# Two-layer graph-attention and mixture-of-experts kernel on eight cores: the opening rearranged (weight fold, biases, variance, order of two DVE steps)

## What was changed

Another order and another division of the opening's work.

- The difference of the weights to their last column is taken on ACT (with the sign turned, the last column as the bias operand); the column of ones in the normalised x becomes minus one, and the scale of `v` gets a minus sign, which gives the same products.
- The three biases are loaded straight into their columns of `folded`, one value per partition, in place of three rows turned by PE and copied by DVE.
- Variance plus epsilon is made on DVE after each group's statistics; POOL makes the negated mean and the shift for groups 0 and 2 only.
- One of four `keep_clock_pe` matmuls (products whose result nobody reads) between the first two turns of x goes.
- On DVE the low half of `t` is made before its half of the first mask.

```diff
-        bias_row = sb("bias_row", [1, 3, D])
+        w_last = sb("w_last", [P, 3])
...
-        def first_rstd_gp(gp, k):
-            g, n = RSTD_STEPS[k], RSTD_STEPS[k + 1] - RSTD_STEPS[k]
-            mine = slice(GROUP * g, GROUP * (g + n))
-            gp.wait_ge(post.aggregated, GROUP * (g + n))
-            gp.tensor_scalar(first["var"][:, mine], first["mv"][:, mine, 1], EPS, None, ALU.add)\
-              .then_inc(post.var_done, n)
-            gp.tensor_scalar(first["neg"][:, mine], first["mv"][:, mine, 0], -1.0, None, ALU.mult)\
-              .then_inc(first_neg, n)
-            gp.wait_ge(post.var_done, g + n)
-            gp.tensor_tensor(first["rstd"][:, mine], first["var"][:, mine], minus_half[:, 0:GROUP * n], ALU.pow)\
-              .then_inc(post.rstd_done, n)
-            gp.wait_ge(post.rstd_done, g + n)
-            gp.wait_ge(first_neg, g + n)
-            gp.tensor_tensor(first["shift"][:, mine], first["neg"][:, mine], first["rstd"][:, mine], ALU.mult)\
-              .then_inc(first_shift, n)
+        def first_var_dve(dve, g):
+            mine = slice(GROUP * g, GROUP * (g + 1))
+            dve.wait_ge(post.aggregated, GROUP * (g + 1))
+            dve.tensor_scalar(first["var"][:, mine], first["mv"][:, mine, 1], EPS, None, ALU.add).then_inc(post.var_done, 1)
+
+        def first_rstd_gp(gp, g):
+            mine = slice(GROUP * g, GROUP * (g + 1))
+            on_act = g % 2 == 0
+            if on_act:
+                gp.wait_ge(post.aggregated, GROUP * (g + 1))
+                gp.tensor_scalar(first["neg"][:, mine], first["mv"][:, mine, 0], -1.0, None, ALU.mult)\
+                  .then_inc(first_neg, 1)
+            gp.wait_ge(post.var_done, g + 1)
+            gp.tensor_tensor(first["rstd"][:, mine], first["var"][:, mine], minus_half[:, 0:GROUP], ALU.pow)\
+              .then_inc(post.rstd_done, 1)
+            if on_act:
+                gp.wait_ge(post.rstd_done, g + 1)
+                gp.wait_ge(first_neg, g // 2 + 1)
+                gp.tensor_tensor(first["shift"][:, mine], first["neg"][:, mine], first["rstd"][:, mine], ALU.mult)\
+                  .then_inc(first_shift, 1)
...
             keep_clock_pe(pe, 0, 6)
-            pe.wait_ge(qkv_b_loaded, 48)
+
+        def fold_act(act):
+            act.wait_ge(w_turned, 1)
+            act.activation(w_last[:, :], bank[W_BANK][:, ONE:3 * D:D], ACT.Copy).then_inc(w_folded, 1)
+            act.wait_ge(w_folded, 1)
             for w in range(3):
-                mm = pe.matmul(bank[V_BANK][:, 2 * D + w:2 * D + w + 1], bias_row[0:1, w, :], ident[0:1, 0:1],
-                               start=True, stop=True)
-            mm.then_inc(bias_turned, 1)
-
-        def fold_dve(dve):
-            dve.wait_ge(w_turned, 1)
-            for w in range(3):
-                dve.tensor_scalar(folded[:, w, 0:ONE], bank[W_BANK][:, w * D:w * D + ONE],
-                                  bank[W_BANK][:, w * D + ONE:(w + 1) * D], None, ALU.subtract).then_inc(w_folded, 1)
-
-        def fold_bias_dve(dve):
-            dve.wait_ge(bias_turned, 1)
-            dve.tensor_copy(folded[:, :, ONE], bank[V_BANK][:, 2 * D:2 * D + 3]).then_inc(w_folded, 1)
+                act.activation(folded[:, w, 0:ONE], bank[W_BANK][:, w * D:w * D + ONE], ACT.Identity,
+                               bias=w_last[:, w:w + 1], scale=-1.0).then_inc(w_folded, 1)
 
         def join_pe(pe):
             pe.wait_ge(w_folded, 4)
+            pe.wait_ge(qkv_b_loaded, 48)
...
-            act.activation(v16[:, GROUP * g:GROUP * (g + 1), 0, :], tiles_of(V_BANKS[g]), ACT.Copy, scale=1.0 / WSCALE)\
+            act.activation(v16[:, GROUP * g:GROUP * (g + 1), 0, :], tiles_of(V_BANKS[g]), ACT.Copy, scale=-1.0 / WSCALE)\
...
-            dve.scalar_tensor_tensor(v16[:, mine, 1, :], tiles_of(V_BANKS[g]), 1.0 / WSCALE, v16[:, mine, 0, :],
+            dve.scalar_tensor_tensor(v16[:, mine, 1, :], tiles_of(V_BANKS[g]), -1.0 / WSCALE, v16[:, mine, 0, :],
...
-                gp.memset(b[:, :, ONE:D], 1.0).then_inc(consts_made, 1)
+                gp.memset(b[:, :, ONE:D], -1.0).then_inc(consts_made, 1)
...
-            for w, b in enumerate((a["bq"].rearrange("e o -> o e"), a["bk"].rearrange("e o -> o e"),
-                                   a["bv"].rearrange("(o e) -> o e", o=1))):
-                act.dma_start(bias_row[:, w, :], b).then_inc(qkv_b_loaded, 16)
+            for w, b in enumerate((a["bq"], a["bk"], a["bv"].rearrange("(e o) -> e o", o=1))):
+                act.dma_start(folded[:, w, ONE:D], b, allow_slow_non_contiguous=True).then_inc(qkv_b_loaded, 16)
+            fold_act(act)
             first_centre_act(act, 0)
...
             first_turn_pe(pe, 0)
-            keep_clock_pe(pe, 0, 4)
+            keep_clock_pe(pe, 0, 3)
             first_turn_pe(pe, 1)
...
-            first_stats_dve(dve, 0)
-            first_stats_dve(dve, 1)
-            fold_dve(dve)
-            first_stats_dve(dve, 2)
-            fold_bias_dve(dve)
-            first_stats_dve(dve, 3)
+            for g in range(GROUPS):
+                first_stats_dve(dve, g)
+                first_var_dve(dve, g)
             first_centre_dve(dve, 1)
             split_dve(dve, early_splits[:1], 0)
             first_lo_dve(dve, 0)
             first_centre_dve(dve, 3)
             first_lo_dve(dve, 1)
+            t_dve(dve, 0)
             mask_dve(dve, at[0], 0, 0)
-            t_dve(dve, 0)
             first_lo_dve(dve, 2)
             first_lo_dve(dve, 3)
             attention_dve(dve)
```

More of the change, by code:

```diff
@@ L132, in two_layer_graph_moe @@
         w_turned, w_folded, w_joined = sem("w_turned"), sem("w_folded"), sem("w_joined")
-        bias_turned = sem("bias_turned")
         w1a_loaded, g_loaded, w2a_loaded = sem("w1a_loaded"), sem("g_loaded"), sem("w2a_loaded")
@@ L303, in two_layer_graph_moe @@
-        RSTD_STEPS = (0, 1, 2, 3, 4)
+        def first_var_dve(dve, g):
[17 more added lines that the diff above has]
+                  .then_inc(first_shift, 1)
@@ L304, in two_layer_graph_moe @@
         TURN_BANK = (4, 5, 2, 3)
         def first_centre_act(act, g):
-            act.wait_ge(first_shift, g + 1)
+            act.wait_ge(first_shift, g // 2 + 1)
             if g >= 2:
@@ L1644, in _ @@
             gp.wait_ge(consts_made, 6 + EXPERTS)
-            for k in range(len(RSTD_STEPS) - 1):
-                first_rstd_gp(gp, k)
+            for g in range(GROUPS):
+                first_rstd_gp(gp, g)
             A = at[0]
```

## The computation

```python
def _layernorm(x, axis=-1, eps=1e-05):
    m = jnp.mean(x, axis=axis, keepdims=True)
    v = jnp.var(x, axis=axis, keepdims=True)
    return (x - m) / jnp.sqrt(v + eps)

def _L0_gnn_ref(x, adj, Wq, bq, Wk, bk, Wv, bv):       # x 2048x128, adj 2048x2048
    q = x @ Wq.T + bq
    k = x @ Wk.T + bk
    v = x @ Wv.T + bv
    scores = q @ k.T / jnp.sqrt(jnp.asarray(d, q.dtype))
    scores = jnp.where(adj > 0, scores, neg)
    att = jax.nn.softmax(scores, axis=-1) @ v
    return jax.nn.elu(att)

def reference(x, adj, ...):
    x = x + _L0_gnn_ref(_layernorm(x), adj, ...)
    x = x + _L0_ffn_ref(_layernorm(x), ...)            # 8 experts, top 2, gelu
    x = x + _L1_gnn_ref(_layernorm(x), adj, ...)       # second graph attention
    x = x + _L1_ffn_ref(_layernorm(x), ...)            # 8 experts, top 2, relu
    return x
```

## The kernel as it stood

| | us |
|---|---|
| median of 3 runs | 255.32 (255.31 to 255.81) |
| the profiled execution, its own time | 255.13 |
| its span on the slowest core (core 5) | 253.3 |
| spans of all cores | 252.5 to 253.3 |
| busy on that core: PE / DVE / ACT / POOL | 232.3 / 196.7 / 153.3 / 124.5 |
| opening, up to the first scores matmul (L487) | 17.53 |
| last masked maximum of the attention loop (L508) starts | 126.9 |

### Its profile

How to read it: one execution, slowest core, us unless ns; L and a number is a source line. 1 busy time by engine, 2 the same in 40 slices (tenths; PEclk the granted TensorE clock), 3 DMA queues, 4 the chain that set the end, 5 groups by cost and what they waited for, 6 DMA issues and landing times. The chain is left out here.

```text
span 253.3 us, 4876 instructions; the slowest of 8 cores (252.5 to 253.3 us)
## 1 busy us (share of the span) xinstructions
PE 232.3 (92%) x1575; PEld 158.4 (63%) x1575; DVE 196.7 (78%) x622; ACT 153.3 (61%) x266; POOL 124.5 (49%) x180
## 2 busy tenths in 40 slices
PE   1979779999999998999998999999999989898895
PEld 1646447787777776777777744444545433796694
DVE  1988999888989899998977449889389667647643
ACT  2455676567676775868666775644646737762451
POOL 2799999766566899566001431463654160301100
PEclk9999999999999999999999999999999999999999
DMA  5895665464441434680000000000000000000000
GB/s 157 244 291 172 232 203 176 166 250 170 164 148 53 177 126 166 219 282 1 3 0 0 4 0 0 0 3 1 4 0 0 1 3 0 1 3 0 0 3 21
DMA packets 6814, 21.79 MB, mean 86 GB/s; under 512 B 1499, under 2 KB 4230, under 8 KB 4486
## 3 DMA queue, kind: packets, MB, share of 16 engines
q1 hardware_dynamic: 6640, 21.29, 24.8%
q10 hardware_dynamic: 150, 0.20, 0.3%
HBM read 21.35 MB, written 0.13 MB: 85 GB/s over the span
## 5 line engine op out<-in xcount | busy, mean ns | idle before, releaser
L462 POOL TENSOR_SCALAR mask_slot<-slotA 128x256 bf16<-128x256 int32 x56 | 64.5, 1152 | 21.2 <-DVE mx L508 18.1
L549 ACT ACTIVATE pT<-bank 128x512 f16<-128x512 f32 x64 | 38.0, 598 | 30.3 <-PE bank L531 30.0
L571 PE MATMUL bank<-pT,v 128*128 128x256 f16 x384 | 51.4, 273 | 0.0
L544 DVE TENSOR_TENSOR pT<-bank,pT 128x512 f16<-128x512 f32 x64 | 42.8, 685 | 9.0 <-ACT pT L549 8.1
L487 PE MATMUL bank<-xT,tT 128*128 128x512 f16 x192 | 44.1, 379 | 0.5 <-DVE tT L400 0.5
L531 PE MATMUL bank<-ident,z 128*128 128x128 f32 x256 | 38.4, 274 | 4.5 <-DVE pT L544 3.7
L571 PEld LDWEIGHTS bank<-pT,v 128*128 128x128 f16 x384 | 37.4, 98 | 3.8
L531 PEld LDWEIGHTS bank<-ident,z 128*128 128x128 f32 x256 | 29.7, 141 | 10.5 <-issue 5.7
L508 DVE CUSTOM_DVE_ANT_0 z<-bank,mask_slot 128x512 f32<-128x512 f32 x56 | 35.2, 683 | 0.6
L846 PE MATMUL bank<-hid_ring,w2a 128*128 128x512 f32 x64 | 33.7, 610 | 0.8 <-DVE hid_ring L836 0.6
L822 ACT ACTIVATE hid_ring<-bank,b1a 128x512 f32<-128x512 f32 x32 | 21.9, 688 | 17.5 <-PE bank L815 17.1
(11 more groups left out here) (220 smaller groups left out, 362.2 us busy)
## 6 DMA issues: line engine op xcount, KB each, us to landing
slotA<-in_adj SPq DMA_DIRECT2D x16, 1024.0 KB, 6.3
x<-in_x SPq DMA_DIRECT2D x4, 256.0 KB, 5.5
w1b_raw<-in_w1b SPq DMA_DIRECT2D x1, 1024.0 KB, 10.2
w2b<-in_w2b SPq DMA_DIRECT2D x1, 1024.0 KB, 12.1
raw<-in_w1a SPq DMA_DIRECT2D x1, 512.0 KB, 8.1
w2a<-in_w2a SPq DMA_DIRECT2D x1, 512.0 KB, 7.1
raw<-in_wqkv ACTq DMA_DIRECT2D x1, 192.0 KB, 4.6
out<-x SPq DMA_DIRECT2D x1, 128.0 KB, 1.9
```

The lines of the kernel that those rows point to most:

```text
L462: return eng.tensor_scalar(mask_of(n)[:, cols], adj_slot[:, n % ADJ_RING, cols], 0.0, MASKED, ALU.is_le, ALU.mult)
L544: eng.tensor_tensor(pT16[:, u // 2, keys, 1, rows], src, pT16[:, u // 2, keys, 0, rows], ALU.subtract).then_inc(A.s[f"spilled{q % 2}"], 1)
L549: eng.activation(pT16[:, u // 2, keys, 0, rows], src, ACT.Copy).then_inc(A.s["spilled_hi"], 1)
L571: mm = pe.matmul(bank[6 + w][:, 0:PAIR * P], v16[:, j, s, :], pT16[:, w, j, t, :], start=j == 0 and n == 0, stop=j == TILES - 1 and n == 2)
```

## Measured

Change in run time: +0.28%.

The changed kernel took 256.34 us (median of 12 runs, 254.88 to 257.02), the kernel before 255.40 us beside it. The ratio is 1.0028 with a 95% interval of 1.0014 to 1.0041: slower by 0.28%, where 254.6 us and a gain were forecast.

The account below looks back on a forecast made before the run. The prediction took POOL's second mask, released by the adjacency tile's landing, to bound the gain: 0.86 us for POOL, 0.1 off for the bias columns, so 255.3 less 0.75 is 254.6 us, between 253.8 and 255.6.

Parts of the forecast that it names:

- That the rest of DVE's gain turns into a harmless longer wait at POOL's second mask: At 24.55 us DVE waits 0.81 us for POOL; DVE gains 1.4 us, POOL 0.86, the rest becomes a longer wait.
- That a fixed time for the masks is right: POOL's second mask, eight pieces from 14.69 us, can start once the adjacency tile lands at 13.83; POOL gains 0.86 us.
- The forecast gain: Over the whole kernel: 0.75 us off 255.3, giving 254.6 us.
- The 0.1 us for the bias columns: 384 transfers of 4 bytes while x and the adjacency are loading take 0.1 us off the gain.
- The first masked maximum at 17.2 us: In the opening: DVE centres group 3 near 12.8 us and reaches its first maximum near 17.2, 1.4 us earlier.
- The rival that was named: First adjacency tile 1.5 us or more late, or PE's products slow into the first scores: about 255.9 us; slower, chance 0.13.

Follow-up runs that it names:

- second trace of the changed kernel: The changed kernel run again, unaltered, to trace its eight cores a second time; 257.85 us in this one execution.
- first trace: The profiled execution of the changed kernel, the quickest of its 12 runs; 254.88 us.

## Review

### Why the prediction was wrong

**The main cause.** On some of the eight cores PE now idles longer near 25 us, its granted clock falls to 1.2 GHz for 3.4 us or more, the score products behind run slower, and the slowest core sets the time. Eight unread products put into that idle time, with all else of the change kept, took the time from 256.34 us (ratio to the kernel before 1.0028) to 255.32 us (0.9986). In two traces of the changed kernel, three of sixteen cores show the half clock there. The worst idled 2.82 us, its twelve score products took 4.79 us in place of 2.75, and it ended at 256.0 us while the other seven ended at 252.1 to 253.7. It is 3.1 us behind the average core of before: its first maximum is 1.0 us earlier, DVE's wait for the late first mask adds 1.4 to 1.5 us, and the two steps at half clock behind it (second to third tile, third to fourth) add 0.7 and 2.0 us. In the trace of the kernel before all eight cores idle 1.62 or 1.63 us there, and none has the half clock.

**That the rest of DVE's gain turns into a harmless longer wait at POOL's second mask: this step failed.** The prediction saw rightly that POOL's masks hang on the adjacency tile and that DVE, being early, waits for them, and it took off only what POOL gains. But it followed DVE and POOL alone, and priced at nothing what PE does meanwhile. PE waits for DVE's low halves behind that mask. On eight of the sixteen cores traced it idles 2.0 to 2.8 us there in place of 1.62, though DVE's own wait for the second mask stays at 0.83 or 0.84 us (before 0.81), and three of these eight lost the clock. On the other eight the wait is shorter than before or gone. The plainest proof is the run that made the opening quickest: with six more unread products before 13 us the first masked maximum came at 17.21 us, 1.0 us earlier than before, five of eight cores fell to the half clock at 27 to 29 us, and the kernel took 257.23 us.

**The order of DVE's two steps: no term in the sum.** The change makes the low half of `t` ahead of DVE's half of the first mask, and the prediction gives this nothing. PE's first scores, which need that half, then start 1.4 to 1.8 us before the first masked maximum in the second trace of the changed kernel (1.66 on the core shown), where it was 1.05 to 1.07 us. On the five of its cores where nothing else is late, PE's idle time near 25 us grew by just that difference, from 1.62 to between 2.00 and 2.23 us, and two of the five lost the clock. That this order is the source is read from the traces; no run put it back alone.

**That a fixed time for the masks is right: only half.** Before, POOL's last power released both the masks and DVE's last centring. One event set both, so most of the tile's lateness was hidden, and all cores had the same idle time. With POOL's chain shorter, the masks hang on the transfer (POOL waits for it on seven of eight cores in the first trace, before on one), while PE and DVE hang on x and on PE's pace. The two now drift against each other from core to core: the standard deviation of the spans goes from 0.39 to 0.88 us, with the mean at 252.95 us in both. The prediction read one core; the metric is the largest of eight.

**The forecast gain.** Filling PE's idle time gives back 1.02 of the 1.74 us between forecast and measurement. The rest is not the clock: the average core of the filled kernel takes 252.62 us against 253.07 of the kernel before, measured beside it, so 0.45 us came where 0.75 were forecast, and the longest of eight gained 0.22 us (253.49 against 253.71).

**The 0.1 us for the bias columns: too small.** The queue of the weights and biases carries 576 packets after the change and 150 before. The last group of x lands 0.5 us later and the first adjacency tile 0.35 us later (13.56 for 13.21 us, mean of eight). The Trainium skill says, in "DMA: Bandwidth & Descriptors", Rules for kernel authors, that a transfer whose last dimension isn't contiguous lowers to one descriptor per element; 426 packets more, for three columns of 128 values, agree with it in kind. With the rows back and their copy on DVE at its old place the mean span is 252.49 us, 0.46 under that of the changed kernel. The columns alone, in the kernel before, gave 256.30 us, a ratio of 1.0041. They are enough to make the kernel slower, but not needed: with the rows back, the rest of the change still took 255.99 us, a ratio of 1.0023, and showed two cores with the half clock. How the 0.9 us divides between the two parts isn't settled, as the intervals overlap.

**The first masked maximum at 17.2 us: mis-sized.** It came at 18.12 us on average, 18.21 before. POOL's part was nearly right: its last power was to end near 12.4 us instead of 14.33 and ends at 12.77 on the slowest core. But DVE starts the statistics of two groups 1.38 us apart where it was 1.23, since a variance step and its wait stand between them, and x lands later. PE idles until DVE has centred the second group; on three of eight cores of the first trace its clock is then at 1.2 GHz for 6.8 us, until 17.4 to 18.1 us, and on the slowest of them the three products of t take 1.46 us where they took 0.81. On the three cores that kept the full clock the maximum came at 17.73, 17.89 and 18.16 us, the last one with x landing 0.8 us later than on average. The lower clock in the opening is not what made the kernel slower: removing it made it slower still.

**The rival that was named.** The prediction put 0.13 on slower and 255.9 us, by a tile that comes 1.5 us late or by slow products of PE up to the first scores. That the measured 256.34 us lies near is in part luck. The tile was 0.35 us later on average, and over 1.5 us later than the old mean on one of sixteen cores (1.8 us); and slow products in the opening weren't the cause. The price was paid 10 us behind, in the scores of the third tile, on cores where PE had got ahead of DVE: by the new order, by a late mask, or by both.

### What to carry to other kernels

Before an early stage is made quicker, ask what each other engine will wait for once it is, PE too: a wait that costs nothing by the sum can idle PE long enough for its clock to fall, and then it costs the work behind it as well. Where one event releases two chains they stay in step on every core; when they are cut apart, look at all cores of several executions and at the longest, not at one core's timeline. A mere exchange of two steps on one engine is a change as well: it sets how far ahead the engine behind it runs. Unread products belong into the idle time that the trace shows before the expensive products, not where they only make PE arrive earlier.

### What the runs showed of the hardware

- PE's granted clock fell in idle times of 2.2 to 2.8 us, or up to 1.4 us behind them, on 12 of the 16 cores that had such an idle time near 25 us; four kept it (2.46, 2.55, 2.57 and 2.82 us). On the 40 cores of the unfilled kernels with 1.1 to 2.1 us it never fell there. The levels are those that the Trainium skill names in "TensorE: Matmul & The Clock Gate", Part 1 (1.2 and 2.4 GHz): 0.50 and 1.00 in the stretches shown.
- On the 12 cores that lost it, the step from the third tile to the fourth took 6.8 to 8.28 us in place of 6.28: 0.5 to 2.0 us more in that step.
- A further clock of 0.81 stood for 3.6 to 3.9 us at 23 to 25 us on two cores of the filled kernel and on four of the kernel with bias rows and the copy at its old place, all six on one half of the chip (cores 4 to 7). On the five of them without the half clock near 27 us the step stayed at 6.28 to 6.38 us.
- Two executions of the changed kernel gave 254.88 and 257.85 us. With a spread of this kind a single profile can show the better side of a change that is slower by the median.
